# A layer kernel on 8 cores: the down product's part order and buffers, the gates at the end, and the order of small work on ScalarE and VectorE

**Profile.** One profiled execution on the slowest core, in us unless ns is written; L12 is line 12 of the kernel. 1 busy time (PEld: TensorE's weight loads), 2 busy tenths in 40 slices (PEclk: granted clock), 3 DMA queues, 4 the chain that ended last, 5 costly groups with the idle time before them and its releaser, 6 DMA issues.

```text
span 3453.3 us, 51246 instructions; the slowest of 8 cores (3436.4 to 3453.3 us)
## 1 busy us (share of the span) xinstructions
PE 3291.4 (95%) x14997; PEld 1494.8 (43%) x15298; DVE 1506.1 (44%) x1944; ACT 1415.5 (41%) x2365; POOL 1758.9 (51%) x1300
## 2 busy tenths in 40 slices
PE   3899999989999999999999999999999999999898
PEld 2344444434444444444444444444444444444343
DVE  6676666572222222222222222224315163553877
ACT  6455555534444444444444444444433321111233
POOL 6655554645446445445455455455455444543432
PEclk9999999999999999999999999999999999999999
DMA  7446776455455454554454455457545377767987
GB/s 247 138 150 183 207 181 199 145 191 143 132 147 138 136 154 132 133 163 129 135 157 137 132 156 141 131 156 202 170 147 201 116 255 244 261 228 253 293 306 267
DMA packets 197227, 616.01 MB, mean 178 GB/s; under 512 B 20064, under 2 KB 106336, under 8 KB 143200
## 3 DMA queue, kind: packets, MB, share of 16 engines
q1 hardware_dynamic: 156224, 557.91, 48.0%
q0 software_dynamic: 18432, 33.56, 7.0%
q10 hardware_dynamic: 22304, 21.26, 3.0%
HBM read 465.85 MB, written 180.36 MB: 187 GB/s over the span
## 4 chain that ended last, share of the span: by engine, by line
PE 81%; DMA 8%; issue 3%; DVE 3%; ACT 3%; POOL 1%; SPq 0%; ACTq 0%; DVEq 0%; POOLq 0%
PE ps L763 77%; DMA acc<-f 2%; DMA raw<-wj 2%; PE ps_s L705 1%; PE ps_s L701 1%; ACT wring L902 1%; DMA acc<-prev 1%; POOL wring L580 1%; DVE bset L1027 1%; DMA out<-prev 1%; DVE stats L1111 1%; DMA prev<-xb 1%; DMA ctx<-ctxst 1%; ACT yst L881 1%; DMA bset<-x 1%
## 5 line engine op out<-in xcount | busy, mean ns | idle before, releaser
L763 PE MATMUL ps<-bset,wring 128*128 128x512 bf16 x14053 | 3200.6, 380 | 93.7 <-DVE f L1074 23.5
L763 PEld LDWEIGHTS ps<-bset,wring 128*128 128x128 bf16 x14336 | 1400.4, 98 | 1802.7 <-issue 141.6
L580 POOL TENSOR_TENSOR wring<-raw 128x512 bf16<-128x512 f32 x960 | 1255.3, 1334 | 742.3 <-PE ps L763 601.6
L590 POOL TENSOR_TENSOR wring<-raw 128x1024 bf16<-128x1024 bf16 x160 | 370.1, 2343 | 450.2 <-PE ps L763 450.2
L1189 DVE TENSOR_TENSOR ps<-stg,ps 128x512 f32<-128x512 f32 x256 | 177.6, 694 | 949.6 <-ACT stg L989 949.5
L1169 DVE TENSOR_TENSOR ps<-ps,stg 128x512 f32<-128x512 f32 x256 | 178.8, 699 | 538.5 <-PE ps L763 532.8
L989 ACT COPY stg<-ps 128x512 f32<-128x512 f32 x256 | 149.8, 585 | 638.4 <-PE ps L763 635.8
L604 POOL DMA_DIRECT2D wbf<-wd x128 | 72.8, 569 | 422.8 <-PE ps_s L705 418.0
L957 ACT COPY stg<-ps 128x512 f32<-128x512 f32 x256 | 149.5, 584 | 315.0 <-PE ps L763 315.0
L893 ACT CAST s2o<-ps_s 128x512 bf16<-128x512 f32 x256 | 150.1, 586 | 297.3 <-PE ps_s L705 297.3
L902 ACT CAST wring<-raw 128x512 bf16<-128x512 f32 x384 | 217.9, 619 | 51.7 <-PE ps L763 38.7
(11 more groups left out here) (70 smaller groups left out, 1077.8 us busy)
## 6 DMA issues: line engine op xcount, KB each, us to landing
raw<-wj SPq DMA_DIRECT2D x192, 1024.0 KB, 6.9
f<-acc SPq DMA_DIRECT2D x37, 1024.0 KB, 8.4
wbf<-wd POOLq DMA_DIRECT2D x128, 256.0 KB, 5.5
y<-yst SPq DMA_DIRECT2D x256, 128.0 KB, 5.3
wr<-s2o SPq DMA_DIRECT2D x128, 256.0 KB, 3.9
bset<-y SPq DMA_DIRECT2D x32, 1024.0 KB, 11.9
raw<-wr SPq DMA_DIRECT2D x32, 1024.0 KB, 9.8
acc<-f SPq DMA_DIRECT2D x32, 1024.0 KB, 9.6
```

The costliest lines, as they stand in the source:

```text
L580: s_ws.inc(e.tensor_tensor(wring[j % 2][:, w * 1024 + u * 512:w * 1024 + (u + 1) * 512], raw[u][:, a * 512:(a + 1) * 512], raw[u][:, b * 5 ...
L590: s_ws.inc(e.tensor_tensor(wring[j % 2][:, w * 1024:(w + 1) * 1024].rearrange("p (u x) -> p u x", u=2), rawd[j % 2][:, :, a], rawd[j % 2][ ...
L763: ins = e.matmul(bank(q, role), wring[job(q) % 2][:, w * 1024 + k * 128:w * 1024 + (k + 1) * 128], b5d[:, place(q, b), half_of(q), k, :], ...
```

**Timings so far.**

- time, three runs: 3457.3, 3478.0, 3489.48 us; median 3478.0
- profiled execution: 3454.98 us; span of its slowest core 3453.3 us (cores 3436.4 to 3453.3)
- busy, share of span: PE 3291.4 us (95%), DVE 44%, ACT 41%, POOL 51%
- chain of waits that ended last: PE 81%, DMA 8%, issue 3%, DVE 3%, ACT 3%, POOL 1%
- PE matmuls in full slices of 50 us: 229 or 230 (3050 to 3200 us), granted clock 1.00, DMA share 0.62 to 0.80
- PE matmuls, 3000 to 3050 us: 187, DMA share 0.81, 287 GB/s
- PE matmuls, the five slices from 3200 to 3450 us: 190, 171, 181, 187, 195; granted clock 0.97, 0.93, 0.93, 0.93, 0.98; DMA share 0.87, 0.90, 0.87, 0.81, 0.74; 284, 298, 298, 285, 269 GB/s
- pieces of DMA in the chain near 3000 us: acc<-f 17.88 us, acc<-prev 9.33, acc<-f 20.56, f<-acc 8.67
- pieces of DMA in the chain, 3181 to 3303 us: acc<-prev 18.08 us, acc<-f 9.21 and 23.26, acc<-prev 11.93, prev<-xb 6.45, out<-prev 12.31, prev<-xb 7.29, out<-prev 11.48, prev<-xb 7.26
- DMA, median from issue to landing: f<-acc 1024 KB 8.4 us, acc<-f 1024 KB 9.6 us, wbf<-wd 256 KB 5.5 us

**Reference program.**

```python
xn = layernorm(x)                               # x: (8, 2048, 2048), one entry per core
q, k, v = xn @ Wq.T + bq, xn @ Wk.T + bk, xn @ Wv.T + bv
kv  = cumsum((elu(k) + 1) * v, axis=1)
s   = ((elu(q) + 1) * kv * 128**-0.5) @ Wo.T + bo
z   = fwht(xn * SU_ug) / 64                     # Walsh-Hadamard over 2048
up  = z @ W_up.T   * (Wscale_ug[:8192] * 64)    # 8192 wide
gt  = z @ W_gate.T * (Wscale_ug[8192:] * 64)
y   = fwht(silu(gt) * up * SU_dp) / 64          # over 8192
out = x + s * silu(y @ W_down.T * (Wscale_dp * 64))
```

**Modification.**

- The blocks of parts 1 and 3 are taken in reversed order (`block`, and the weights on the host), and `prev` has four rooms instead of three (three in part 3). The last four blocks of parts 0 and 1 and two of the last four of part 2 stay in their rooms and are neither stored nor loaded (`kept`, `stored`, `loaded`).
- In part 3 the gates are written by ScalarE to two PSUM banks (`ps_s`) as f32 instead of to one SBUF buffer in bf16; VectorE's product goes back to that bank, and its sum with x goes to `prev`, from where the block is stored to `out`.
- x comes in pieces of 128x512 into four places, asked for by ScalarE two pieces ahead, instead of in blocks of 1 MB by SyncE.
- In VectorE's loop the gated work of a piece (`final`) is put behind the additions that feed TensorE's next products (c22's epilogue, c11) instead of ahead of them.
- In every fourth quad ScalarE's second cast of weights (`wcast`) comes ahead of the copy `vs` instead of behind it.
- At the start the last sums for quads 0 and 2 (`sums0_last`) are made inside VectorE's loop, behind the addition `s_w`, instead of ahead of it; the store `xr` of half 0 comes behind all loads of x and has a semaphore per half; some sums (`BUILD`) are moved by a quad.

```diff
--- before.py
+++ after.py
@@ -77,8 +77,34 @@
 
 
 def block(n):
-    first = J_WO if kind(n) == "o" else J_D
-    return 2 * ((job(n) - first) % 8) + half_of(n)
+    if kind(n) == "o":
+        return 2 * (job(n) - J_WO) + half_of(n)
+    j = (job(n) - J_D) % 8
+
+    return 2 * (j if part(n) % 2 == 0 else 2 * (3 - j // 2) + j % 2) + half_of(n)
+
+
+def local(n):
+    return (n - Q_D) % 16
+
+
+def kept(n):
+
+    return local(n) >= 12 if part(n) < 2 else part(n) == 2 and local(n) in (12, 13)
+
+
+def stored(n):
+    return part(n) < 3 and not kept(n)
+
+
+def before(n):
+
+    a = Q_D + 16 * (part(n) - 1)
+    return next(m for m in range(a, a + 16) if block(m) == block(n))
+
+
+def loaded(n):
+    return part(n) > 0 and not kept(before(n))
 
 
 def place(n, b):
@@ -86,8 +112,12 @@
 
 
 def room(n):
-    m = n - Q_D
-    return m % 3 if part(n) < 3 else m % 2
+
+    if part(n) == 3:
+        return local(n) % 3
+    if part(n) == 2 and local(n) >= 14:
+        return 17 - local(n)
+    return local(n) % 4
 
 
 def room_before(n):
@@ -225,14 +255,13 @@
             sl = [sbd("sl0", [128, 2048], BF16)]
             prev2 = sbd("prev2", [128, 2048], F32)
             xl0 = sbd("xl0", [128, 2048], F32)
-            gb = sbd("gb", [128, 512], BF16)
             sl.append(sbd("sl1", [128, 2048], BF16))
 
         xt = [b5d[:, i, 1].rearrange("p k t -> p (k t)").bitcast(F32) for i in range(7)]
         xt += [f16[:, 0:2048], f16[:, 2048:4096], stg[:], wring[1][:, 0:4096].bitcast(F32), xroom[:]]
         xt += [xt[7], xt[8], xt[9], xt[11]]
-        prev = [f16[:, 0:2048], f16[:, 2048:4096], prev2[:]]
-        xl = [xl0[:], prev2[:]]
+        prev = [f16[:, 0:2048], f16[:, 2048:4096], prev2[:], xl0[:]]
+        xp = [xl0[:, i * 512:(i + 1) * 512] for i in range(4)]
 
         ps = [gctx.enter_context(nc.psum_tensor(f"ps{i}", [128, 512], F32)) for i in range(6)]
         with ExitStack() as t_:
...
@@ -261,15 +290,16 @@
         s_ys = [sem("ys0"), sem("ys1")]
         s_se = sem("se"); s_ss = [sem("ss0"), sem("ss1")]
         s_wb = [sem("wb0"), sem("wb1")]; s_s2m = sem("s2m"); s_s2e = sem("s2e"); s_wrs = [sem("wrs0"), sem("wrs1")]
-        s_pl = [sem(f"pl{i}") for i in range(3)]; s_pst = [sem(f"pst{i}") for i in range(3)]
-        s_po = [sem("po0"), sem("po1")]
-        s_xl = [sem("xl_0"), sem("xl_1")]; s_sl = [sem("sl_0"), sem("sl_1")]
+        s_pl = [sem(f"pl{i}") for i in range(4)]; s_pst = [sem(f"pst{i}") for i in range(4)]
+        s_po = [sem(f"po{i}") for i in range(3)]
+        s_xl = [sem(f"xl_{i}") for i in range(4)]; s_sl = [sem("sl_0"), sem("sl_1")]
         s_g = sem("g"); s_gm = sem("gm"); s_fo = sem("fo")
 
         DQ = range(Q_D, NQ)
         PACC = {n: i for i, n in enumerate(m for m in DQ if part(m) > 0)}
-        LOADS = {n: sum(room(a) == room(n) for a in DQ if part(a) > 0 and a <= n) for n in DQ}
-        STORES = {n: sum(room(a) == room(n) for a in DQ if part(a) < 3 and a <= n) for n in DQ}
+        LOADS = {n: sum(room(a) == room(n) for a in DQ if loaded(a) and a <= n) for n in DQ}
+        STORES = {n: sum(room(a) == room(n) for a in DQ if stored(a) and a <= n) for n in DQ}
+        OUTS = {n: sum(room(a) == room(n) for a in DQ if part(a) == 3 and a <= n) for n in DQ}
         UQ = {n: i for i, n in enumerate(m for m in range(2 * J_UG, 2 * J_WO) if kind(m) == "u")}
         GQ = {n: i for i, n in enumerate(m for m in range(2 * J_UG, 2 * J_WO) if kind(m) == "g")}
         EQ = {n: i for i, n in enumerate(m for m in range(2 * J_UG) if kind(m) in "kq")}
@@ -346,8 +376,12 @@
             e.wait_ge(s_ws.h, 10 * j + 8 + 2 * u)
             e.wait_ge(s_wc.h, 4 * j + 2 * u + 2)
 
-        def wait_loaded(e, n):
-            e.wait_ge(s_pl[room(n)].h, 16 * LOADS[n])
+        def wait_partial(e, p, n):
+
+            if loaded(n):
+                e.wait_ge(s_pl[room(n)].h, 16 * LOADS[n])
+            else:
+                wait_done(e, p, before(n))
 
         def wait_room(e, n):
 
...
@@ -453,17 +487,11 @@
                 wait_room(e, n)
                 e.dma_start(prev[room(n)], acc_d[block(n)]).then_inc(s_pl[room(n)].h, 16)
 
-            def load_x_block(n):
-                m = fin(n)
-                if m == 1:
-
-                    e.wait_ge(s_pst[2].h, 16 * STORES[n - 2])
-                if m >= 2:
-                    e.wait_ge(s_po[m % 2].h, 16 * (m // 2))
-                elif m == 0:
-                    for i in range(2):
-                        e.wait_ge(s_wrs[i].h, 16 * 64)
-                e.dma_start(xl[m % 2], xb_d[block(n)]).then_inc(s_xl[m % 2].h, 16)
+            def load_first_x():
+
+                e.wait_ge(s_pst[3].h, 16 * STORES[Q_D + 46])
+                for t, p in enumerate((12, 21, 11, 22)):
+                    e.dma_start(xp[t], xb_d[block(Q_D + 48)][:, PIECE[p]:PIECE[p] + 512]).then_inc(s_xl[t].h, 16)
 
             def load_s_block(n):
                 m = fin(n)
...
@@ -510,8 +538,7 @@
                 if i == 9:
                     load_raw(0, 0)
                     load_raw(0, 1)
-                if i == 13:
-                    store_xr(0)
+            store_xr(0)
             load_raw(1, 0)
             load_raw(1, 1)
             store_xr(1)
...
@@ -553,9 +578,9 @@
                 if n % 4 == 3 and J_D <= nxt < NJ - 2:
                     load_ready(nxt + 2)
                 store_ctx(n - 1, 22)
-                if n >= Q_D + 49:
-                    load_x_block(n)
-                if n + 1 < NQ and n + 1 in PACC:
+                if n == Q_D + 48:
+                    load_first_x()
+                if Q_D <= n + 1 < NQ and loaded(n + 1):
                     load_acc(n + 1)
                 load_b(n, 22)
                 store_side(n, 4)
...
@@ -820,8 +845,15 @@
 
                             for i in range(2):
                                 e.wait_ge(s_ys[i].h, 64 * 32)
+                                e.wait_ge(s_wrs[i].h, 16 * 64)
                     o = PIECE[p]
                     s_p0.inc(e.copy(prev[room(n)][:, o:o + 512], src))
+
+            def load_x_piece(m):
+
+                n, t = Q_D + 48 + m // 4, m % 4
+                o = PIECE[(12, 21, 11, 22)[t]]
+                e.dma_start(xp[t], xb_d[block(n)][:, o:o + 512]).then_inc(s_xl[t].h, 16)
 
             def final(n, t):
                 if n not in PACC or part(n) < 3:
@@ -829,14 +861,16 @@
                 p = (12, 21, 11, 22)[t]
                 m = 4 * fin(n) + t
                 wait_done(e, p, n)
-                if m >= 1:
-                    e.wait_ge(s_gm.h, m)
-                elif m == 0:
-                    for i in range(2):
-                        e.wait_ge(s_wrs[i].h, 16 * 64)
+
+                if m >= 2:
+                    e.wait_ge(s_fo.h, m - 1)
+                    if m + 2 < 64:
+                        load_x_piece(m + 2)
+                else:
+                    e.wait_ge(s_s2e.h, 256)
                 et = 2 * (block(n) // 2) + p // 10 - 1
                 o = PIECE[p]
-                s_g.inc(e.activation(gb[:], prev[room(n)][:, o:o + 512], AF.Silu, bias=0.0, scale=dss[:, et:et + 1]))
+                s_g.inc(e.activation(ps_s[m % 2][:], prev[room(n)][:, o:o + 512], AF.Silu, bias=0.0, scale=dss[:, et:et + 1]))
 
             def load_zx(k):
                 if k < len(ZX):
...
@@ -982,6 +1017,8 @@
                 epilogue(n - 1, 22)
                 evacuate(n, 4)
                 final(n - 1, 3)
+                if n % 4 == 0 and n >= 4:
+                    wcast(nxt - 1, 1)
                 if n < NQ:
                     wait_mm(e, n, M1)
                     if n >= 2:
@@ -991,8 +1028,6 @@
                     wcast(1, 0)
                     wcast(1, 1)
                 evacuate(n, 5)
-                if n % 4 == 0 and n >= 4:
-                    wcast(nxt - 1, 1)
                 evacuate(n, 6)
 
         @blk.vector
@@ -1001,7 +1036,8 @@
 
             BUILD = {}
             for h in range(2):
-                at = [(2 * h - 1, s) for s in range(1, 7)] + [(2 * h, s) for s in range(1, 5)]
+                at = [(-1, s) for s in range(1, 7)] if h == 0 else [(0, 5), (0, 6)] + [(1, s) for s in range(1, 5)]
+                at += [(2 * h, s) for s in range(1, 5)]
                 BUILD.update({a: (h, i) for i, a in enumerate(at)})
 
 
@@ -1070,7 +1106,7 @@
                 elif k == "d" and part(n) > 0:
                     dst = prev[room(n)][:, PIECE[p]:PIECE[p] + 512]
                     wait_result(e, p, n)
-                    wait_loaded(e, n)
+                    wait_partial(e, p, n)
                     s_pd.inc(e.tensor_tensor(dst, dst, src, op=ALU.add))
 
             def scan(half, c):
@@ -1096,13 +1132,14 @@
                 m = 4 * fin(n) + t
                 r = fin(n) % 2
                 s_t = sl[r][:, o:o + 512]
-                x_t = xl[r][:, o:o + 512]
+                p_t = prev[room(n)][:, o:o + 512]
                 e.wait_ge(s_sl[r].h, 16 * (fin(n) // 2 + 1))
                 e.wait_ge(s_g.h, m + 1)
```

(47 more changed lines are left out.)

**Effect.** Faster: a run takes 1.1% less time than it did.

| | before | after |
|---|---|---|
| time, median of 11 runs of each | 3483.74 us | 3447.14 us |
| ratio after to before | | 0.989, 95% interval 0.9858 to 0.9922 |
| profiled execution, span of its slowest core | 3453.3 us | 3422.2 us |
| first s_w addition to that of quad 240 / 240 to 255 / 255 to the end of the span | 3113.5 / 216.7 / 22.3 us | 3094.8 / 213.3 / 23.8 us |

The kernel became 1.1% faster, 36.6 us by the medians and 31.1 us by the slowest cores of the two profiled executions; the mean span of the eight cores fell by 26.8 us, from 3443.6 to 3416.8. The forecast was 3420 us with 3396 to 3449 as range: the time is inside it, 2 us from its upper end, and the gain is 37 us instead of 58.

A forecast was written before the change was run, and what follows sets the result against it. The prediction took TensorE to bound the kernel, with the change acting where it is not fed. Terms 40 (last part and seams) + 15 (casts) + 3 (start) = 58 us, from 3478 to 3420 us, range 3396 to 3449.

The forecast's parts named there:

- The cast: ScalarE's casts cost TensorE 21.1 us in 41 waits; casting two microseconds earlier covers half a microsecond each time: 15 us.
- The start: At the start TensorE's wait of 8.2 us shrinks, but the moved sums then stand ahead of c11: 3 us gained.
- The last part: Last 250 us and the seam before: gaps of 48 and 9 us, 15 to 20 us left there, 40 come back.
- The lost time: TensorE's missing matmuls: 221 x 0.216 = 48 us in the last 250 us, another 9 us in the slice from 3000 us.
- The 9 us of the seam: The slice from 3000 us lacks 42 matmuls, another 9 us; acc stores and loads leave the path.
- What would not return: Part 3 still moves about 64 MB in 193 us, 330 GB/s, and its rooms stay nearly full: 15 to 20 us remain.
- VectorE's relief: Part 3: gated pair of 747 + 1013 ns becomes two of about 690 with PSUM gates, some 24 us for 64 pieces.
- The rival: Part 3: late x loads on ScalarE hold VectorE's sums and ScalarE's copy, 16 quads grow 3 us each: 3508 us; slower 0.04.

**Why the prediction was right or wrong.**

**The main causes of the gain are the place of the cast (15.2 us, on every core) and the start (8 us). What was missed is the last part of the down product, which its transfers still hold.** By the means of the eight cores the span fell by 26.8 us: 7.9 at the start and in k, v and q, 15.2 in the gate and up stage, 1.4 at the seam where blocks are loaded again, and 6.0 in the last part, where most of the gain was expected. The change took back 2.6 between the gate stage and that seam, and 1.2 behind the last quad's first addition. The 37 us of the medians are more than these, and where the rest lies was not traced.

**The cast (forecast 15 us): right.** In every fourth quad ScalarE's second cast of weights stood behind the copy vs of a PSUM bank, and TensorE waited about half a microsecond for it each time. With the cast ahead, 120 quads took 1553.9 us instead of 1569.1; with it put back, 1569.1 us again. The copy behind it did not hold anything up: TensorE is busy 1554.0 of 1554 us there.

**The start (forecast 3 us): too small.** The step that failed was that the four sums, moved behind the first addition, would then stand ahead of c11 and cost back most of their wait. They took 10.3 us there, but TensorE had other products to go on with and waited 2.0 us. With VectorE's old order the first s_w addition came at 97.3 us instead of 89.4, with the store of xr back among the loads of x at 92.6 (means of the cores). The forecast had not counted the store at all. By quad 8 VectorE's order is worth 3 to 4.5 us and the store 2 to 4, together most of the 8.1 us of lead.

**The last part (forecast 40 us with its seams): the step that failed.** From the seam to the end it gave 6.2 us: 1.4 at the seam, 6.0 in part 3, less 1.2 at the end. TensorE's own weight loads, 56 to a quad and all in the traces, say the same: from quad 224 to the last load 431.3 us before and 424.6 after, where 32 quads of 12.1 us are 388. Two terms were mis-sized.

- The lost time was 48 us on the slowest core (436.2 us; 43 in the mean), not 57. The 9 us of the seam were right, 8.6 by the weight loads. In part 3 it was 39 us and not 48: the last slice that the forecast counted runs to 3450 us, and the last weight load stands at 3442 us, so 8 us of the end were taken for gaps. Matmul records missing from the trace made a smaller part, 924 where the same slices hold 936 weight loads.
- What would not return was set at 15 to 20 us and is 40 on the slowest core, 36 in the mean. The forecast took 64 MB at a rate that the DMA engines had nearly reached. What it left out is that x in pieces costs more of their time. The queues from quad 240 to 255, before, with x in blocks (packets, MB, share of 16 engines):

```profile
q1 hardware_dynamic: 9536, 62.58, 84.7%
```

After, q10 being ScalarE's queue with the x pieces:

```profile
q1 hardware_dynamic: 7244, 42.72, 59.3%
q10 hardware_dynamic: 7764, 14.15, 26.8%
```

0.847 x 217 us / 62.58 MB is 2.9 us of DMA time per MB. The pieces, in rows of 2 KB instead of 8 KB, take 0.268 x 213 / 14.15 = 4.0 us per MB (3.8 to 4.2 on the eight cores). So 5.7 MB less is moved and the engines work as long, 184 and 183 us. The size of the rows alone does not make the price: in the gate and up stage the stores of transformed weights, also in 2 KB packets, took 3.0 us per MB, and stores in 1 KB packets 2.9. The Trainium skill, DMA: Bandwidth & Descriptors, section Why small descriptors are slow (HBM only), names a fixed overhead of about 3 cycles for each packet beside one cycle for each 32 bytes. For 2 KB that is under 5%, an estimate from the page's figures, and the rows here show a third, so this overhead is not the cause. Why these loads are dearer stays open, and how much of part 3 comes back with x in larger rows was not run.

That the transfers hold most of part 3 is what the runs show. Without the loads of x (15.7 MB) the stretch took 187.5 us on every core instead of 208.8 in the mean, with the same work on VectorE: 21 of the 28 us lost came back. Without the loads of acc (14.7 MB), x as before, it took 191.5 us. The 6 us above 181 that are left without x are TensorE's waits for VectorE, in the program's order. The way from the traffic to TensorE goes through x: its loads are 53% of the chain that ended last in this stretch of the changed kernel, and the stores of acc, 16% of it before, are gone from it as forecast. But VectorE's waits for x are no measure of the loss. With x asked for sooner VectorE waited 4 us for it, with VectorE's old order 53 us, in the changed kernel 29 us, and the stretch took 210.3, 206.0 and 208.8 us in the mean. Asking sooner also made ScalarE and VectorE wait longer for each other, so that run does not tell what x on time would be worth.

**VectorE's relief (forecast 24 us of its time): right in size, small in effect.** Its busy time in the stretch fell from 180.6 to 155.6 us in the mean. The pair was dear before because both operands lay in SBUF while GpSimd worked there. On the slowest core the 46 products that no GpSimd sum overlapped took 419 ns, the 18 others 1440; of the sums with x, 52 took 692 ns and the 12 others 2010. With the gate in PSUM both take 693 and 692 ns, overlapped or not, so an undisturbed product became dearer and the relief is all from the overlap. The Trainium skill, SBUF — State Buffer, section Who interferes with whom, says that a VectorE instruction with two SBUF inputs contends with a GpSimd instruction that reads SBUF; the trace agrees. With the gates back in SBUF the stretch took 8.4 us longer (217.2 us). As part 3 as a whole gained 6.0 us, other parts of the change took some 2 us back; x in pieces is the likely one, by its DMA time, but that was only argued.

**The rival (3508 us, late x pieces hold each quad 3 us longer): its first half came true.** The pieces landed after 10 us (median, 17 at most), VectorE waited 29 us for them, and c22, for which TensorE waits, came late (20.6 us in part 3). But these waits replaced the ones before instead of adding to them: TensorE waited 29.0 us in part 3 before and 27.3 after.

**A loss that nobody forecast.** Each of parts 0 and 1 takes 1.1 us more than before (194.8 and 195.1 us, now 195.9 and 196.2, by the weight loads). It stayed with the casts put back and with VectorE's order put back, and its cause was not looked for.

**The range held by luck.** The start and the cast gave 23 us where 18 were forecast. With the last part's gain as it was and 3 us at the start instead of 8, the time would have been about 3452 us, outside it.

**What to carry to other kernels.**

Where the DMA share of a stage is near 0.9, put a price on transfers in time of the DMA engines (share times span over MB, for each queue), not in bytes: loading x in pieces with 2 KB rows made that time a third dearer per MB. Compare a stage on all eight cores before crediting it with a few microseconds. A stretch that is the same on every core is held by the program (187.5 us on all eight without the loads of x), and one that scatters (201.6 to 213.3 us with them) by something outside it. The total of an engine's waits for a buffer is no measure of what it costs: take the transfers out and look at the stage's length. A small wait that returns in every fourth step, as the cast's half a microsecond, is cheap to remove and safe to forecast; read it by comparing the starts of one instruction per step.

**What was not expected of the hardware.**

- Loads with small rows are dearer than stores with the same rows, by the packet records of the traces. The 2 KB rows of x took 4.0 us of DMA time per MB beside larger packets at 3.0 (0.593 x 213 / 42.72), and 4.2 us in the run without acc. The first four pieces, which go through SyncE's queue, took 4.4, so it is not ScalarE's queue. The median packet took 84 ns, the mean 131: a part of them takes much longer. Stores in 2 KB packets took 98 ns in the mean, 3.0 us per MB, at a DMA share of 0.54.
- Removing about the same bytes helped unequally: 187.5 us without x, 191.5 us without acc (means). The DMA time of x is 57 us of the stretch and that of 14.7 MB in blocks 44 us (2.96 x 14.7), which goes the same way.
- TensorE's granted clock was 1.00 (2.4 GHz) in the slice from 3200 us, in which the engine was busy 42.8 of 50 us, 0.93 in the next, with a part of it at 1.2 GHz, and 1.00 again in the slice from 3350 us. From quad 240 to 255 it was at 1.2 GHz for 24 us in all before, 10 us after and never in the run without x. At half the speed that is up to 12 and 5 us lost, so what a gap costs is partly paid behind it.
